# A DLRM tower with three CIN layers: one row of eight gathers for step 0, W1 in ten pieces, step 1's scratch ahead of the diagonal

## The chip, the cores and the metric

One core of a Trainium2 chip runs the whole program. The metric is the time of one execution on the device in microseconds (us); the figure for a kernel is the median of its runs. The engines have short names in the profile: PE is TensorE (PEld its weight loads), DVE is VectorE, ACT is ScalarE, POOL is GpSimd, SP is SyncE, which issues most of the DMAs. Each engine works through its own instructions in order and is held only by semaphores.

## The reference

```python
# ids [512, 39]; 39 tables of 16 columns; f0 [39*39, 128], f1 and f2 [128*39, 128]
e  = stack([tbl_f[ids[:, f]] for f in range(39)], axis=1)      # [512, 39, 16]
xk, outs = e, []
for W in (f0, f1, f2):
    z   = einsum('bfd,bgd->bfgd', e, xk).reshape(b, f * g, d)
    xk  = einsum('bpd,pm->bmd', z, W)                          # x1, x2, x3
    outs.append(xk)
z = concatenate(outs, axis=1).sum(axis=-1)                     # [512, 384]
h = relu(concatenate([z, dense_ctx], 1) @ W_top1 + b_top1)
h = relu(h @ W_top2 + b_top2)
y = h @ W_top3                                                 # [512, 1]
```

## The kernel before

The 512 samples are cut into 64 tiles of 8 samples; one tile is 8 x 16 = 128 columns (sample, then embedding column). Three tiles make a step, so there are 22 steps, 0 to 21, the last with one tile. Four matters follow each other for a step.

*Rows.* POOL gathers the embedding rows, one indirect DMA for each eighth of a step (117 rows: 39 fields x 3 tiles). `gather` does it for steps 1 and later and takes its row numbers from `rows_now`, into which `take_rows` has copied them from `rows_sb`. Step 0 is special. It has `first_gathered`, and a gather of it fetches three samples of one tile; a tile has eight samples, so it takes three gathers with one sample over, nine for the three tiles.

*x1, the first layer.* For steps 1 and later the gathered rows go to a scratch in HBM and come back in two layouts, `x0_rep` and `x0_shifted` (`to_scratch_and_back`, on SP). DVE multiplies the two into seven chunks of pairs (`multiply_pairs`) and PE sums each with W0 (`sum_pairs`). At which chunk of the step before these stand is set by the lists `AT_MULTIPLY...` and `AT_SUM...`, one pair of lists for step 0, one for step 1 and one for the rest. Step 0 does without the scratch: `expand_tile` (DVE) spreads the gathered rows of a tile, `repeat_tile`, `shift_tile` and `tile_rows` (PE) lay them out by matmuls, `multiply_tile` (DVE) and `sum_tile_pairs` (PE) make x1, and `round_tile` (ACT) and `rest_of_tile` (DVE) split it into a rounded part `x1_hi` and the rest `x1_lo`. That is done for tile 0 before anything else, and for tiles 1 and 2 between the chunks of step 0 (`TILE_..._AT`).

*y, the second layer.* For each tile, ten chunks of four fields: `y_chunk` is three matmuls of 512 columns on PE (`x1_hi` with W1 rounded, with W1's rest, and `x1_lo` with W1 rounded) into one of five PSUM banks. ACT (`multiply`) or DVE (`accumulate`) multiplies each chunk by the embeddings; DVE and POOL add up the products into `x2`. A bank is free again when its chunk has been multiplied. In step 0 the chunks are numbered 0 to 29 over its three tiles. W1 (2.5 MB) is loaded by SP in six pieces of 832 columns, and ACT (`round_w1`) and DVE (`rest_of_w1`) split each piece; tile 0's `y_chunk` waits for the pieces that it reads. The first piece is issued at once, the others when the third gather has been handed to the queue (`first_begun`).

*S, the third layer's input.* SP copies a step's `x0_rows` into a block diagonal `x0_diag` (`diag`, eight small DMAs); `make_s` (PE) multiplies it with `x2` and `copy_s` (ACT) moves the result out. Both stand at chunk 8 of the tile that follows.

After step 21 come the third layer and the top layers. `load_later` (SP) fetches their weights, 1.7 MB, in twelve DMAs. At the program's start PE runs `WARM_UP` small matmuls on the identity.

SP's order before is written out by hand:

```python
diag(0, 0, 0)
to_scratch_and_back(1, 1, 0)
diag(1, 1, 0)
to_scratch_and_back(2, 0, 1)
load_later()
diag(2, 0, 1)
to_scratch_and_back(3, 1, 1)
```

Of the kernel before, what the change touches and what calls it, by code (L numbers as in the profile page):

```python
# [34 lines left out]
P = 128  # L35
# [18 lines left out]
FIRST_COLS = FIRST_GATHERS * GROUPS * DIM  # L54
FIRST_IDS = GROUPS * FIRST_GATHERS
WARM_UP = 23
# [51 lines left out]
TILE_SUMS_ON_AT = {7: 1, 17: 2}  # L108

# [22 lines left out]
GATHERS_BEGUN = 4  # L132
GATHERS_AT = [(4, 5), (6,), (7,), (0,), (1, 2), (3,)]
# [7 lines left out]
AT_S = 8  # L141
R1_LATE = 2
# [3 lines left out]
def program(nc, ids, offsets, table, identity, spread, w0_upper, w0_lower, w1, w2, dense, wt1,  # L146
# [4 lines left out]
    with ctx:  # L151
# [62 lines left out]
        by_tile = S_flat[0:GF, 15 * BATCH:15 * BATCH + GROUPS * FIRST_COLS]  # L214
        first_gathered = S_flat[0:GF, 16 * BATCH:16 * BATCH + FIRST_IDS * DIM]
# [33 lines left out]
        ids_loaded, w0_loaded = sem("ids_loaded"), sem("w0_loaded")  # L249
# [12 lines left out]
        first_begun = sem("first_begun")  # L262
# [276 lines left out]
        def _(act):  # L539
# [105 lines left out]
            for i in range(2, W1_PIECES):  # L645
                round_w1(i)
# [575 lines left out]
```

## Time and profile before

| | |
|---|---|
| median of 3 runs | 650.48 us (648.2 to 652.53) |
| the profiled execution, time | 653.0 us |
| its span | 651.2 us |
| PE busy | 634.4 us (97%) |
| DVE, ACT, POOL busy | 560.1, 545.9, 373.2 us |

The span counts from the first instruction to the last; 1.8 us of the execution lie around it. The times of the rows below are us from the span's start. A row of the timeline gives the start, the busy time, the engine, the line, what it writes and reads, how many instructions are merged in the row, and in brackets how long the engine sat idle before it and what ended that. The arrow `<-` in the brackets names the releaser.

### The profile page before, as it was taken

What the parts mean: (1) busy time and instruction counts of PE and PEld (TensorE: products, weight loads), DVE (VectorE), ACT (ScalarE), POOL (GpSimd) and SP (SyncE); (2) the same over time, 40 slices, a digit from 0 to 9 for tenths busy, and PEclk for the clock granted to TensorE, in tenths of its full rate; (3) what the DMA queues carried; (4) which work ended last, traced back from release to release, by engine and by line L of the source; (5) the groups of instructions that cost most, each with busy time, mean ns of one, the idle gap of its engine ahead of it and who ended that gap; (6) DMA issues with size and microseconds to landing.
All of it is one profiled execution on the core that took longest, in us unless ns stands there. A gap on an engine that the chain in (4) does not pass through costs nothing.

```text
span 651.2 us, 13344 instructions
## 1 busy us (share of the span) xinstructions
PE 634.4 (97%) x2679; PEld 488.6 (75%) x2679; DVE 560.1 (86%) x1427; ACT 545.9 (84%) x1908; POOL 373.2 (57%) x332
## 2 busy tenths in 40 slices
PE   5989989999999999999999999999999999999998
PEld 5876667777777777777777777777777777787675
DVE  2876989989889898898899988989889898898993
ACT  1767688998989989899898898988989989899882
POOL 6764685666656666556567565666656666233002
PEclk9999999999999999999999999999999999999999
DMA  6045233031230321302212033031230212200300
GB/s 228 8 104 144 67 96 101 11 94 30 74 99 12 91 52 52 98 11 91 76 29 97 11 91 99 7 96 24 79 99 12 91 39 65 97 5 8 137 2 0
DMA packets 29834, 42.77 MB, mean 66 GB/s; under 512 B 16791, under 2 KB 25628, under 8 KB 27345
## 3 DMA queue, kind: packets, MB, share of 16 engines
q1 hardware_dynamic: 24019, 41.18, 19.9%
q0 software_dynamic: 5664, 1.36, 2.8%
q8 instruction: 7, 0.11, 0.1%
q14 instruction: 14, 0.11, 0.1%
q10 hardware_dynamic: 130, 0.00, 0.0%
HBM read 39.24 MB, written 1.91 MB: 63 GB/s over the span
## 4 chain that ended last, share of the span: by engine, by line
PE 87%; issue 4%; POOL 4%; DVE 2%; ACT 1%; DMA 1%; POOLq 0%; DVEq 0%
PE y_ps L964 20%; PE y_ps L965 20%; PE y_ps L966 20%; PE x_ps L950 13%; PE s_ps L976 5%; POOL acc_g L492 2%; POOL gathered L482 1%; PE y_ps L1103 1%; PE y_ps L1102 1%; PE y_ps L1101 1%; DMA S<-in_table,rows_sb 1%; ACT prod L598 1%; PE x_ps L1049 1%; PE rows_ps L1036 1%; DVE acc_v L788 0%
## 5 line engine op out<-in xcount | busy, mean ns | idle before, releaser
L598 ACT ACTIVATE prod<-y_ps,x_rows 128x128 f32<-128x128 f32 x1216 | 338.5, 391 | 49.1 <-PE y_ps L966 41.1
L964 PE MATMUL y_ps<-w_hi,x_hi 128*128 128x512 f32 (+1 forms) x640 | 308.7, 482 | 1.9 <-DVE acc_v L781 1.0
L492 POOL TENSOR_TENSOR acc_g<-acc_g,prod 128x512 f32<-128x512 f32 x126 | 171.5, 1361 | 171.7 <-ACT prod L598 170.3
L965 PE MATMUL y_ps<-w_lo,x_hi 128*128 128x512 f32 (+1 forms) x640 | 249.5, 390 | 0.0
L966 PE MATMUL y_ps<-w_hi,x_lo 128*128 128x512 f32 (+1 forms) x640 | 249.1, 389 | 0.0
L781 DVE SCALAR_TENSOR_TENSOR acc_v<-y_ps,x_rows,acc_v 128x128 f32<-128x128 f32 x768 | 215.3, 342 | 3.2 <-PE y_ps L966 0.7
L482 POOL DMA_INDIRECT gathered<-in_table,rows_now x168 | 181.3, 1079 | 55.1 <-issue 39.7
L788 DVE TENSOR_TENSOR acc_v<-acc_v,prod 128x512 f32<-128x512 f32 (+1 forms) x192 | 138.6, 722 | 52.4 <-ACT prod L598 51.6
L964 PEld LDWEIGHTS y_ps<-w_hi,x_hi 128*128 128x128 f32 x640 | 120.4, 188 | 45.1 <-DVE acc_v L781 1.7
L965 PEld LDWEIGHTS y_ps<-w_lo,x_hi 128*128 128x128 f32 x640 | 120.7, 189 | 39.8
L966 PEld LDWEIGHTS y_ps<-w_hi,x_lo 128*128 128x128 f32 x640 | 120.2, 188 | 25.6
L950 PE MATMUL x_ps<-pairs,w 117*128 117x384 f32 (+1 forms) x294 | 116.4, 476 | 2.4 <-DVE pairs L707 2.3
L707 DVE TENSOR_TENSOR pairs<-x_rep,x_shifted 117x384 f32<-117x384 f32 (+1 forms) x147 | 88.5, 603 | 2.2 <-DMA x_shifted<-x_scratch 2.2
L598 ACT ACTIVATE acc_v<-y_ps,x_rows 128x128 f32<-128x128 f32 x256 | 73.3, 381 | 8.5 <-PE y_ps L966 8.1
L598 ACT ACTIVATE acc_g<-y_ps,x_rows 128x128 f32<-128x128 f32 x256 | 74.3, 397 | 0.9 <-PE y_ps L966 0.2
L950 PEld LDWEIGHTS x_ps<-pairs,w 117*128 117x128 f32 x294 | 54.8, 189 | 15.0 <-issue 3.6
L803 DVE TENSOR_TENSOR acc_v<-acc_v,acc_g 128x512 f32<-128x512 f32 x64 | 44.0, 688 | 6.7 <-POOL acc_g L492 1.8
L976 PE MATMUL s_ps<-x_diag,x 128*128 128x320 f32 x128 | 45.1, 434 | 1.4 <-DVE x L816 1.4
L577 ACT ACTIVATE S<-s_ps 128x320 f32 (+1 forms) x64 | 29.2, 456 | 13.9 <-PE s_ps L976 11.7
L976 PEld LDWEIGHTS s_ps<-x_diag,x 128*128 128x128 f32 x128 | 24.1, 189 | 8.5 <-issue 1.5
L535 POOL TENSOR_TENSOR s_lo<-prod,s_lo 128x512 fp32r<-128x512 f32 x3 | 4.2, 1438 | 39.1 <-DVE prod L917 39.1
L809 DVE TENSOR_TENSOR acc_v<-acc_v 128x256 f32<-128x256 f32 x64 | 26.5, 414 | 0.0
(120 smaller groups left out, 330.8 us busy)
## 6 DMA issues: line engine op xcount, KB each, us to landing
x_shifted<-x_scratch SPq DMA_DIRECT2D x20, 1228.5 KB
x_rep<-x_scratch SPq DMA_DIRECT2D x21, 175.5 KB
x_diag<-x_rows SPq DMA_DIRECT2D x176, 7.5 KB
gathered<-in_table,rows_now POOLq DMA_INDIRECT x168
S<-in_w SPq DMA_DIRECT2D x6, 416.0 KB, 6.6
w_raw<-in_w SPq DMA_DIRECT2D x1, 1344.0 KB, 7.6
x_scratch<-gathered SPq DMA_DIRECT2D x21, 58.5 KB
w_raw<-in_w SPq DMA_DIRECT2D x1, 960.0 KB, 4.7
```

The lines of the kernel that those rows point to most:

```text
L482: nc.gpsimd.indirect_dma_start(out=gathered[:, par, r * DIM:(r + 1) * DIM], out_offset=None, in_=table, in_offset=bass.IndirectOffsetOnAxi ...
L492: nc.gpsimd.tensor_tensor(acc_g[:, tp, 0:width], acc_g[:, tp, 0:width], prod[:, SLOT[c], 0:width], ALU.add).then_inc(g_op, 1)
L598: last = nc.scalar.activation(into[:, i * CROSS:(i + 1) * CROSS], y_bank(c)[:, i * CROSS:(i + 1) * CROSS], ACT.Copy, scale=x0_rows[:, par, ...
L707: nc.vector.tensor_tensor(pairs[0:rows, buf, 0:width], x0_rep[0:rows, 0:width], shifted, ALU.mult).then_inc(pairs_ready, 1)
L781: nc.vector.scalar_tensor_tensor(lane, y_bank(c)[:, i * CROSS:(i + 1) * CROSS], x0_rows[:, par, t, f:f + 1], lane, ALU.mult, ALU.add).then ...
L788: nc.vector.tensor_tensor(acc_v[:, tp, lanes], acc_v[:, tp, lanes], prod[:, SLOT[c], lanes], ALU.add).then_inc(v_op, 1)
L803: nc.vector.tensor_tensor(acc_v[:, tp, :], acc_v[:, tp, :], acc_g[:, tp, :], ALU.add).then_inc(folded, 1)
L950: mm(out, w0[0:rows, w], pairs[0:rows, buf, 0:width], start=first, stop=final).then_inc(pairs_used, 1)
L964: mm(y, hi, w1_hi[:, w], start=True, stop=False)
L965: mm(y, hi, w1_lo[:, w], start=False, stop=False)
L966: mm(y, lo, w1_hi[:, w], start=False, stop=True).then_inc(y_for_vector if KIND[c] == MULT_V else y_for_scalar, 1)
L976: mm(s_ps[:, 0:SPT * FCOLS], x2[:, tp, :], x0_diag[:, par, t, :], start=True, stop=True).then_inc(s_made, 1)
```

## The change

Step 0's ids are laid out as one row of 24 samples, so that eight gathers fetch them: gathers 0 to 2 hold all of tile 0, 3 to 5 complete tile 1, 6 and 7 tile 2 (`FIRST_PARTS`). The ids of step 0 come by a DMA of their own, ahead of the rest. Steps 1 and 2 gather straight from `rows_sb`, without `take_rows`. W1 comes in ten pieces, one for each chunk, and SP issues the first of them when tile 0's three gathers have landed; five pieces are split ahead of step 0, the others between tile 0's chunks. SP writes step 1's scratch ahead of step 0's diagonal, loads it back after three of the diagonal's eight DMAs, and `load_later` stands after step 3's scratch. `make_s` and `copy_s` of step 0's first two tiles move from chunks 18 and 28 to 25 and 28. The lists for the pairs of steps 1 and 2 and for tile 2's pairs are moved. There are 19 warm-up matmuls in place of 23.

```diff
-W1_PIECES = 6
-W1_COLS = FIELDS * CROSS // W1_PIECES
+W1_BEGUN = 5
-FIRST_GATHERS = -(-SPT // GROUPS)
-WARM_UP = 23
+FIRST_PARTS = [0, 3, 6, SPT]
+WARM_UP = 19
-AT_MULTIPLY_FIRST = [20, 21, 22, 23, 24, 25, 26]
-AT_SUM_FIRST = [22, 23, 24, 25, 26, 27, 28]
-AT_MULTIPLY_SECOND = [5, 6, 8, 10, 12, 14, 17]
-AT_SUM_SECOND = [9, 11, 13, 15, 17, 20, 23]
+AT_MULTIPLY_FIRST = [18, 20, 21, 22, 24, 25, 26]
+AT_SUM_FIRST = [21, 22, 23, 25, 26, 27, 28]
+AT_MULTIPLY_SECOND = [7, 9, 11, 13, 15, 17, 19]
+AT_SUM_SECOND = [10, 13, 15, 17, 19, 21, 24]
+AT_EXPAND = 2
-TILE_PAIRS_AT = {3: 1, 13: 2}
-TILE_PAIRS_ON_AT = {4: 1, 14: 2}
+TILE_PAIRS_AT = {3: 1, 12: 2}
+TILE_PAIRS_ON_AT = {4: 1, 13: 2}
+TAKEN_FROM = 3
+FIRST_DIAG = 3
+FIRST_S_AT = {25: 0, 28: 1}
...
-            sp.dma_start(ids_sb[:, :], ids).then_inc(ids_loaded, 16)
+            sp.dma_start(ids_sb[:, 0:SPT], ids[:, 0:SPT]).then_inc(first_ids_loaded, 16)
             sp.dma_start(identity_sb[:, :], identity).then_inc(identity_loaded, 16)
+            sp.dma_start(ids_sb[:, SPT:STEPS * SPT], ids[:, SPT:STEPS * SPT]).then_inc(
+                ids_loaded, 16)
+            sp.dma_start(spread_sb, spread).then_inc(spread_loaded, 16)
...
-            for i in range(W1_PIECES):
-                if i == 1:
-                    sp.wait_ge(first_begun, 1)
+            for i in range(Y_CHUNKS):
+                cols = w1_piece(i)
+                if i == 0:
+                    sp.wait_ge(first_done[0], FIRST_PARTS[1] * 16)
+                sp.dma_start(w1_raw[:, cols], w1[:, cols]).then_inc(w1_loaded[i], 16)
...
-            diag(0, 0, 0)
-            to_scratch_and_back(1, 1, 0)
+            to_scratch(1, 1, 0)
+            diag(0, 0, 0, range(FIRST_DIAG))
+            back(1, 1, 0)
+            diag(0, 0, 0, range(FIRST_DIAG, SPT))
             diag(1, 1, 0)
             to_scratch_and_back(2, 0, 1)
-            load_later()
             diag(2, 0, 1)
             to_scratch_and_back(3, 1, 1)
+            load_later()
...
+            for t in range(GROUPS):
+                for r in range(FIRST_PARTS[t], FIRST_PARTS[t + 1]):
+                    nc.gpsimd.indirect_dma_start(
+                        out=first_gathered[:, r * DIM:(r + 1) * DIM], out_offset=None, in_=table,
+                        in_offset=bass.IndirectOffsetOnAxis(ap=rows_sb[:, r:r + 1], axis=0),
+                    ).then_inc(first_done[t], 16)
+                if t == 0:
+                    gp.wait_ge(ids_loaded, 16)
+                    nc.gpsimd.tensor_tensor(rows_sb[:, SPT:STEPS * SPT], ...)
...
-                    pe.wait_ge(w1_lo_ready, -(-(c * YF * CROSS + width) // W1_COLS))
+                    pe.wait_ge(w1_lo_ready, c + 1)
```

On POOL, at the program's start, the row numbers (`rows_sb`), the gathers of step 0 (they write `S`, in which `first_gathered` lies) and those of steps 1 and 2 (`gathered`) stand in this order before:

```order
L518 TENSOR_TENSOR rows_sb<-ids_sb,offsets_sb 117x177
L524 DMA S<-in_table,rows_sb 117x16 x9
L469 COPY rows_now<-rows_sb 117x8
L482 DMA gathered<-in_table,rows_now 117x16 x8
L469 COPY rows_now<-rows_sb 117x8
L482 DMA gathered<-in_table,rows_now 117x16 x4
L492 TENSOR_TENSOR acc_g<-acc_g,prod 128x512
```

and now:

```order
L537 TENSOR_TENSOR rows_sb<-ids_sb,offsets_sb 117x8
L543 DMA S<-in_table,rows_sb 117x16 x3
L549 TENSOR_TENSOR rows_sb<-ids_sb,offsets_sb 117x168
L543 DMA S<-in_table,rows_sb 117x16 x5
L501 DMA gathered<-in_table,rows_sb 117x16 x12
L511 TENSOR_TENSOR acc_g<-acc_g,prod 128x512
```

The sum of row numbers is split in 8 and 168 columns, one gather and both copies are gone, and the larger sum stands behind tile 0's gathers.

On ACT, from tile 0's repeated rows (`S<-y_ps`) to the chunks of tile 0, the rounding of W1 (`w_hi<-S`) stands in this order before:

```order
L636 ACTIVATE w_hi<-S 128x832
L560 ACTIVATE S<-y_ps 117x128
L564 ACTIVATE x_rows<-x_ps 128x39
L636 ACTIVATE w_hi<-S 128x832
L571 ACTIVATE x_hi<-x_ps 128x128
L636 ACTIVATE w_hi<-S 128x832 x4
L598 ACTIVATE acc_v<-y_ps,x_rows 128x128 x4
L598 ACTIVATE acc_g<-y_ps,x_rows 128x128 x4
```

and now:

```order
L583 ACTIVATE S<-y_ps 117x128
L587 ACTIVATE x_rows<-x_ps 128x39
L664 ACTIVATE w_hi<-S 128x512 x2
L594 ACTIVATE x_hi<-x_ps 128x128
L664 ACTIVATE w_hi<-S 128x512 x3
L621 ACTIVATE acc_v<-y_ps,x_rows 128x128 x4
L664 ACTIVATE w_hi<-S 128x512
L621 ACTIVATE acc_g<-y_ps,x_rows 128x128 x4
L664 ACTIVATE w_hi<-S 128x512 x2
```

Before, 1664 of W1's 4992 columns are rounded ahead of tile 0's `x_hi` and the rest right behind it; now 1024 are, 1536 follow behind it, and the rest stands between the first chunks' products.

On SP, from step 1's scratch to the loop (`x_scratch<-gathered` writes it, `x_rep` and `x_shifted` load it back), the order before:

```order
L436 DMA x_diag<-x_rows 16x3x40 x8
L406 DMA x_scratch<-gathered 117x128
L406 DMA x_scratch<-gathered 60x128
L415 DMA x_rep<-x_scratch 117x1x384
L424 DMA x_shifted<-x_scratch 117x1x1152
L424 DMA x_shifted<-x_scratch 117x1x1536
```

and now:

```order
L413 DMA x_scratch<-gathered 117x128
L413 DMA x_scratch<-gathered 60x128
L449 DMA x_diag<-x_rows 16x3x40 x3
L424 DMA x_rep<-x_scratch 117x1x384
L433 DMA x_shifted<-x_scratch 117x1x1152
L433 DMA x_shifted<-x_scratch 117x1x1536
L449 DMA x_diag<-x_rows 16x3x40 x13
```

Step 1's scratch is written ahead of all of the diagonal and loaded back after three of its DMAs; the five left join step 1's eight.

## Rows read from the trace of the kernel before

**Rows 1.** Windows of the span: busy time by engine, then PEclk, DMA share, GB/s.

```profile
0.00:20.10 20.10, 12.55 (x78) 12.07 (x78) 5.64 (x9) 4.08 (x7) 13.02 (x17) 0.92 0.56 186
20.10:33.50 13.40, 13.22 (x77) 11.11 (x78) 12.96 (x30) 11.62 (x40) 10.38 (x10) 1.00 0.09 10
201.00:595.00 394.00, 394.00 (x1652) 306.08 (x1651) 351.56 (x938) 352.98 (x1278) 237.04 (x209) 1.00 0.21 59
```

**Rows 2.** Timeline of PE, five idle stretches behind step 0's first chunk.

```profile
38.63 0.91 PE L1049 MATMUL x_ps<-pairs,w 117*128 117x128 f32 x6 [1.11 <-DVE pairs L729]
46.55 0.88 PE L950 MATMUL x_ps<-pairs,w 117*128 117x384 f32 x2 [0.76 <-DVE pairs L707]
66.18 0.88 PE L950 MATMUL x_ps<-pairs,w 117*128 117x384 f32 x2 [1.53 <-DVE pairs L707]
92.05 0.50 PE L964 MATMUL y_ps<-w_hi,x_hi 128*128 128x512 f32 x1 [0.97 <-DVE acc_v L781]
95.50 0.80 PE L976 MATMUL s_ps<-x_diag,x 128*128 128x320 f32 x2 [1.05 <-DVE x L816]
```

**Rows 3.** Timeline of POOL, program's start.

```profile
3.33 0.47 POOL L518 TENSOR_TENSOR rows_sb<-ids_sb,offsets_sb 117x177 int32<-117x177 int32 x1 [2.89 <-DMA ids_sb<-in_ids]
4.13 1.16 POOL L524 DMA_INDIRECT S<-in_table,rows_sb  x1 [0.32 <-POOL rows_sb L518]
6.89 1.86 POOL L524 DMA_INDIRECT S<-in_table,rows_sb  x1 [0.30 <-issue]
16.78 0.20 POOL L469 COPY rows_now<-rows_sb 117x8 int32<-117x8 int32 x1
```

**Rows 4.** DMA issues: the gathers issued at 6.89 and 15.78, us to landing.

```profile
S<-in_table,rows_sb POOLq DMA_INDIRECT x1, 6.4
...
S<-in_table,rows_sb POOLq DMA_INDIRECT x1, 2.4
```

**Rows 5.** Timeline of DVE, tile 0's expansion.

```profile
13.36 0.31 DVE L716 TENSOR_TENSOR S<-S 117x144 f32<-117x144 f32 x1 [5.47 <-DMA S<-in_table,rows_sb]
```

**Rows 6.** Timeline of PE, tile 0's layout, first chunk, tile 1's layout.

```profile
13.81 0.45 PE L1029 MATMUL y_ps<-S 117*117 117x128 f32 x2 [3.39 <-DVE S L716]
15.31 2.04 PE L1036 MATMUL rows_ps<-S 117*117 117x128 f32 x8
20.16 0.47 PE L964 MATMUL y_ps<-w_hi,x_hi 128*128 128x512 f32 x1 [0.74 <-ACT x_hi L571]
24.34 1.04 PE L1036 MATMUL rows_ps<-S 117*117 117x128 f32 x8
```

**Rows 7.** Windows of half a us: PE busy, PEclk, DMA share, GB/s.

```profile
14.50:15.00 0.50, 0.50 (x4) 0.50 0.22 15
```

**Rows 8.** Timeline of ACT, tile 0's rounding to tile 2's rows.

```profile
19.46 0.28 ACT L571 ACTIVATE x_hi<-x_ps 128x128 fp32r<-128x128 f32 x1 [2.86 <-PE x_ps L1049]
19.64 3.25 ACT L636 ACTIVATE w_hi<-S 128x832 fp32r<-128x832 f32 x4
27.14 0.22 ACT L564 ACTIVATE x_rows<-x_ps 128x39 f32<-128x39 f32 x1
```

**Rows 9.** DMA issues of L383, W1's six pieces.

```profile
DMA to landing us min/median/max: 5.4/6.6/8.1
```

**Rows 10.** Timeline of SP's DMA issues, steps 0 to 2.

```profile
27.52 5.22 SPq L436 DMA_DIRECT2D x_diag<-x_rows  x8
55.70 0.83 SPq L424 DMA_DIRECT2D x_shifted<-x_scratch  x1
84.08 0.84 SPq L424 DMA_DIRECT2D x_shifted<-x_scratch  x1
```

**Rows 11.** Timeline of DVE, first pair of steps 2 and 3.

```profile
65.48 0.56 DVE L707 TENSOR_TENSOR pairs<-x_rep,x_shifted 117x384 f32<-117x384 f32 x1 [2.19 <-DMA x_shifted<-x_scratch]
92.25 0.55 DVE L707 TENSOR_TENSOR pairs<-x_rep,x_shifted 117x384 f32<-117x384 f32 x1
```

**Rows 12.** Windows of one us, columns as in rows 1.

```profile
90.00:91.00 1.00, 1.00 (x5) 0.55 (x3) 0.73 (x2) 1.00 (x5) 0.82 (x2) 1.00 0.42 136
```

More of the change, by code:

```diff
@@ L254, in program @@
         rep_ready = sem("rep_ready")
-        w1_loaded = [sem(f"w1_loaded{i}") for i in range(W1_PIECES)]
+        w1_loaded = [sem(f"w1_loaded{i}") for i in range(Y_CHUNKS)]
         mlp_loaded = sem("mlp_loaded")
         w2_loaded = [sem(f"w2_loaded{i}") for i in range(len(W2_LOADS) - 1)]
-        rows_known = sem("rows_known")
+        first_rows_known, rows_known = sem("first_rows_known"), sem("rows_known")
         rows_taken = sem("rows_taken")
@@ L394, in load_later, with to_scratch @@
                     sp.dma_start(dense_raw[rows, :], dense).then_inc(mlp_loaded, 16)
[L396 removed]
+            def to_scratch(s, par, pair):
                 sp.wait_ge(gather_done[par], gathers_to(par, pair))
@@ L407, in to_scratch_and_back, with back @@
                         scratch_written[par], 16)
+            def back(s, par, pair):
                 sp.wait_ge(scratch_written[par], writes_to(par, pair))
@@ L425, in to_scratch_and_back, with diag @@
                         x0_first_loaded if first and begin == 0 else x0_loaded, 16)
-            def diag(s, par, pair):
+            def to_scratch_and_back(s, par, pair):
+                to_scratch(s, par, pair)
+                back(s, par, pair)
+            def diag(s, par, pair, samples=range(SPT)):
                 sp.wait_ge(rows_copied, tile_parts(s))
@@ L433, in diag @@
                 sp.sem_inc(sp_waits_over, 1)
-                for b in range(SPT):
+                for b in samples:
                     rows = slice(b * DIM, (b + 1) * DIM)
@@ L470, in take_rows @@
                     rows_now[:, par, :],
-                    rows_sb[:, bass.ds(s * SPT + FIRST_IDS - SPT, SPT)]).then_inc(rows_taken, 1)
+                    rows_sb[:, bass.ds(s * SPT, SPT)]).then_inc(rows_taken, 1)
             def gather(s, par, pair, which):
-                gp.wait_ge(rows_taken, s)
+                begun = isinstance(s, int) and s < TAKEN_FROM
+                if not begun:
+                    gp.wait_ge(rows_taken, s - TAKEN_FROM + 1)
                 wait(gp, transposed, s - 2)
@@ L503, in step @@
                                 for of, which in FIRST_GATHERS_AT[s][at]:
-                                    if which[0] == 0:
+                                    if which[0] == 0 and of >= TAKEN_FROM:
                                         take_rows(of, of % 2, of // 2)
@@ L642, in _ @@
             copy_tile_rows(0)
+            round_w1(0)
             round_w1(1)
             round_tile(0)
-            for i in range(2, W1_PIECES):
+            for i in range(2, W1_BEGUN):
                 round_w1(i)
@@ L710, in expand_tile @@
             def expand_tile(t):
-                dve.wait_ge(first_done[t], FIRST_GATHERS * 16)
-                shape = [GF, FIRST_GATHERS, GROUPS, DIM]
-                into = by_tile[:, t * FIRST_COLS:(t + 1) * FIRST_COLS]
-                rows = first_gathered[:, t * FIRST_GATHERS * DIM:(t + 1) * FIRST_GATHERS * DIM]
+                begin, end = FIRST_PARTS[t], FIRST_PARTS[t + 1]
+                dve.wait_ge(first_done[t], (end - begin) * 16)
+                shape = [GF, end - begin, GROUPS, DIM]
+                into = by_tile[:, begin * FIRST_COLS:end * FIRST_COLS]
+                rows = first_gathered[:, begin * DIM:end * DIM]
                 nc.vector.tensor_tensor(
-                    into.rearrange("p (g j d) -> p g j d", g=FIRST_GATHERS, j=GROUPS),
+                    into.rearrange("p (g j d) -> p g j d", g=end - begin, j=GROUPS),
                     rows.rearrange("p (g d) -> p g d", d=DIM).unsqueeze(2).to_broadcast(shape),
@@ L873, in _ @@
             expand_tile(1)
-            for i in range(3, W1_PIECES):
+            for i in range(3, W1_BEGUN):
                 rest_of_w1(i)
-            expand_tile(2)
             run_steps(dve, step)
@@ L1006, in step @@
                                 sum_pairs(s + 1, 1 - par, sums_at(s).index(at))
-                        if c == AT_S:
+                        if is_first(s):
+                            if at in FIRST_S_AT:
+                                make_s(s, par, pair, FIRST_S_AT[at])
+                        elif c == AT_S:
                             if t > 0:
@@ L1178 @@
     ids[:BATCH] = x["ids"]
-    first = np.minimum(np.arange(FIRST_GATHERS)[:, None] * GROUPS + np.arange(GROUPS), SPT - 1)
-    first = ids[:SPS].reshape(GROUPS, SPT, FIELDS)[:, first]
-    first = first.transpose(3, 2, 0, 1).reshape(GF, FIRST_IDS)
+    first = ids[:SPS].reshape(SPT, GROUPS, FIELDS).transpose(2, 1, 0).reshape(GF, SPT)
     ids = ids.reshape(STEPS, GROUPS, SPT, FIELDS)[1:].transpose(3, 1, 0, 2).reshape(GF, -1)
```

72 lines of the change are left out of this document (37 added, 35 removed).

## The prediction

> **What bounds the kernel now.** I read the table of windows first, because a share over the whole span hides stages with different limits. In [rows 1] the reader sees that from 201 to 595 us PE is busy for all of 394.00 us, with DVE at 351.56 and ACT at 352.98. So the loop is bound by PE's own work, none of which the change touches, and whatever start it has is kept to the end. In the first 20.1 us PE does only 12.55 us of work, part of it warm-up. Second I read the timeline of PE for idle time behind step 0's first chunk: there are five stretches over 0.5 us, of 1.11, 0.76, 1.53, 0.97 and 1.05 us, each waiting for DVE [rows 2]. Together they are 5.42 us, and none follows before the third layer. The change can therefore act in three places: the 20 us ahead of the first chunk, tile 0's chunks, and those five stretches.
>
> **The change part by part.** The sum is made against the profiled execution, 653.0 us with a span of 651.2; the median of the three runs is 650.48, so 2.5 us come off the end.
>
> *Tile 0's gathers.* POOL starts when the ids have landed, at 3.33, takes 0.47 for 177 columns and issues the first gather at 4.13 and the third at 6.89, 2.76 later [rows 3]. Eight columns are what the copy of 117x8 also has, 0.20 us [rows 3]. With the same 0.32 between, the first gather stands at 3.85 and the third at 6.6. The third needed 6.4 us to land while W1 was being loaded; the last of step 0, issued at 15.78 with the DMA engines nearly idle, needed 2.4 [rows 4]. W1 now waits for these gathers, and W0 is the only large load before them, so I take 2.4 to 2.5 and tile 0's rows at 9.1. Before, the expansion started at 13.36 and DVE had waited 5.47 for it [rows 5]. That is 4.3 us gained. The bounds are the landing times: with 6.4 the rows come at 13.0, a gain of 0.4; below 2.4 nothing was seen.
>
> The Trainium skill has a rule against this (DMA: Bandwidth & Descriptors, section "Queues, rings and completion order"): each DMA engine serves the queue rows that have work in turn, a packet at a time, so that a gather would not have to wait for everything SP has queued. By that rule holding W1 back would buy little, which is the third rival below; the 6.4 against 2.4 us of [rows 4] speak against it here.
>
> *The layout of tile 0.* PE had been idle for 3.39 us when it began at 13.81 [rows 6], and by 14.5 the granted clock was 0.50, which is 1.2 of 2.4 GHz [rows 7]. The eight matmuls at 15.31 took 2.04 us; the same eight for tile 1 at 24.34 took 1.04 [rows 6]. The warm-up had ended at 10.42 (13.81 less 3.39). Its 23 matmuls took no more than 0.3 us each, since 23 such end there and begin about when the ids land at 3.3; four fewer end it near 9.4, so that PE now goes from the warm-up into the layout with almost no idle time. I expect the clock to stay up, and take the 1.0 us of that row pair. The bounds are 0 and 1.5, since the other matmuls of the layout were slow too. The first chunk, at 20.16 [rows 6], moves to 14.9.
>
> *W1.* Now the other side. Before, ACT had two of six pieces done ahead of `x_hi` at 19.46 and did the other four in 3.25 us behind it [rows 8], 0.81 each. Now eight pieces of 512 columns follow. In proportion to the columns they cost 0.50 each, 4.0 together; at the price of a whole old piece 6.5. So ACT loses between 0.75 and 3.25 us, and I take 1.2, nearer the proportional end because 512 columns are nearer to 832 than to none. ACT runs without a gap from there to the copy of tile 2's rows at 27.14 [rows 8], on which tile 1's sums hang, so this delay is on the path; DVE's rests go beside it. The pieces must also have landed: they took 5.4 to 8.1 us each with a queue in front of them [rows 9]. Issued from 9.2 on into an empty queue they should come from about 12 on, every 0.7 us; ACT needs the first two by 14. Behind SP's new wait stand only W1 and step 1's scratch, for which sixteen gathers at 1.38 (half of 2.76) must be out, near 26. Tile 1's gathers, the last of them issued near 11, now run beside W1 and could take 6.4 us to land, to 17, some 2 us behind the first chunk. DVE wants them about 1 us behind it; I count nothing for that, and its worst is 1 us.
>
> Up to here: 4.3 + 1.0 - 1.2 = 4.1 us.
>
> *Step 0's stalls.* The 1.11 at 38.63 ends with tile 2's pairs, which stood behind an accumulation that waits for ACT's product. With the list moved by one chunk the pairs come ahead of it, and the wait goes whole. The 0.76 at 46.55 is step 1's first pair, which stood behind the merge of tile 1. It now stands at chunk 18 and its sum one chunk earlier, and ACT no longer copies S there; some wait is left between the first sums, so I count 0.4. The scratch for it, which SP writes ahead of 5.22 us of diagonal [rows 10], is there in time, since POOL is ahead by a gather and two copies. The matmuls and copies of S are only moved. Sum 5.6.
>
> *Step 1's stall.* PE waits 1.53 at 66.18 for the first pair of step 2 [rows 2], and DVE waits 2.19 for its load until 65.48 [rows 11]. That load was issued at 55.70 [rows 10] with `load_later` right behind it, and took 9.8 us. Without that company, for step 3, it was issued at 84.08 [rows 10] and the DMA engines were still moving 136 GB/s in the us from 90 [rows 12] and almost nothing after, so some 6.5 us. With the pair two chunks later as well, the wait goes: 1.5, sum 7.1.
>
> *Step 2.* `load_later` now follows step 3's load, which by the same 9.8 us lands at 93.9 in the old times, while DVE took that pair at 92.25 [rows 11]. DVE loses 1.6 us there. PE's own wait of 1.05 at 95.50 covers most of that, so I count 0.4 lost, with 0 and 1.6 as ends. The stretches of 0.97 and 1.05 I leave as they are; if both went it would be 2.0 more. Sum 6.7. The twelve DMAs hold SP for some 6 us after that; the next thing in its queue is step 3's diagonal, which waits for step 2's rows and for matmuls of S about as long.
>
> The profiled execution would go to 646.3, the median to 650.5 - 6.7 = **643.8 us**, 1.0% below.
>
> **The rivals.** *W1 paces tile 0.* If W1 in ten pieces lands no faster than it did, counted from the issue (5.4 us for the first, 8.1 for the last [rows 9]), the second piece comes near 15.0. ACT rounds two pieces ahead of `x_hi`, which would then stand at 15.6 instead of 14.2, and the fifth comes near 19. Some 3 us go, and the time is 646.8. For it: 2.5 MB start 6 us later than they did. Against: W0 and the first piece were queued in front of the others then.
>
> *The load merely moves its stall.* Step 2 loses the whole 1.6, and its own stretches stay: 645.0. For it: the same two transfers meet, and the pair is wanted earlier in step 2 than in step 1. Against: PE waits in that place anyway.
>
> *Holding W1 back buys nothing.* If 6.4 us is what the third gather needs for other reasons, the rows come at 13.0, PE is idle as before and its clock falls: 0.4 - 1.2 + 1.5 + 1.5 - 0.4 = 1.8, and 648.7. The two gathers of [rows 4] speak against it.
>
> *The clock falls in tile 0.* PE waits in pieces while ACT and DVE catch up. If the granted clock went to 0.50 in the stretch that was 20.1 to 33.5, PE's 13.22 us of work there [rows 1] would double. The gain of 6.7 is used up when half of it has run at the low level, and with all of it the time is 650.5 - 6.7 + 13.2 = 657.0, slower than before. Against: the clock stood at 1.00 through that stretch with ACT and DVE nearly as busy, and the only fall seen came after 3.39 us of idle PE.
>
> **How the numbers follow.** The forecast has 0.54, with a range of its own from 641.2 (both stretches of step 2 gone, 0.5 more from the clock) to 645.5 (rounding at 2 instead of 1.2, tile 1's gathers late). W1 as pacer has 0.20, the moved stall 0.13, the useless wait 0.08, the low clock 0.05. The range that leaves out no more than 2 in 10 goes from 641.0 to 648.3, which takes in the rivals down to the useless wait's edge. About 1%, 6.5 us, is what a measurement of this kernel can tell from no change; the forecast lies on that border. Some six tenths of its chance lie below 644.0, 0.33, and a little of the moved stall's, 0.05: faster by over 1% 0.38, within 1% 0.57, slower 0.05.
>
> **What would show it.** Tile 0's expansion near 9.1 and the first chunk near 14.9 show the fill; the granted clock there 1.00. The copy of tile 2's rows, at 27.14 before, near 23 shows what W1 costs; ACT waiting for W1's load ahead of `x_hi` shows the first rival. No idle PE at tile 2's sums and at step 2's first sum show the two stalls gone. DVE waiting for `x_shifted` in step 2 shows the moved one. The prediction is wrong if the gathers land later than 10.4, or if PE waits at step 2's sums for longer than the 2.0 us it did.

## The result and the profile after

The changed kernel took 647.74 us in the median of 22 runs (644.57 to 651.5) against 650.83 for the kernel before, a ratio of 0.9939 (95% interval 0.9923 to 0.9956). Timed twice more on other chips the ratio was 0.9891 (0.9854 to 0.9927) and 0.9909 (0.9878 to 0.9941). So it is faster, by 3 to 6 us of 650 by the medians and 4 to 7 by the ratios: 0.6% in the first comparison, 1.1% and 0.9% in the others, so on which side of 1% it lies is not settled. The profiled execution took 646.51 us with a span of 644.7, 6.5 below that of before.

The timeline of PE after the change, columns as in [rows 2]: the layout of tile 0, the first chunk, the layouts of tiles 1 and 2, step 1's first sum, step 1's first chunk, and two places in step 2.

```profile
9.18 0.45 PE L1064 MATMUL y_ps<-S 117*117 117x128 f32 x2 [0.40 <-DVE S L745]
14.19 0.47 PE L996 MATMUL y_ps<-w_hi,x_hi 128*128 128x512 f32 x1 [0.74 <-ACT x_hi L594]
17.36 0.42 PE L1057 MATMUL x_ps<-S 117*128 117x39 f32 x2 [0.85 <-DVE S L745]
21.76 0.42 PE L1057 MATMUL x_ps<-S 117*128 117x39 f32 x2 [0.78 <-DVE S L745]
40.72 0.88 PE L982 MATMUL x_ps<-pairs,w 117*128 117x384 f32 x2 [1.39 <-DVE pairs L735]
52.43 0.47 PE L996 MATMUL y_ps<-w_hi,x_hi 128*128 128x512 f32 x1 [0.15 <-issue]
86.50 0.91 PE L982 MATMUL x_ps<-pairs,w 117*128 117x384 f32 x2 [1.37 <-DVE pairs L735]
89.03 0.80 PE L1008 MATMUL s_ps<-x_diag,x 128*128 128x320 f32 x2 [0.92 <-DVE x L845]
```

The layout comes 4.63 us earlier than in [rows 6], with 0.40 us of idle PE ahead of it instead of 3.39, and the first chunk 5.97 earlier. The waits of 1.11 and 1.53 [rows 2] are gone; that of 0.76 has become 1.39, and in step 2 PE waits for 1.37 and 0.92 where it waited for 0.97 and 1.05. New are the waits of 0.85 and 0.78 ahead of the layouts of tiles 1 and 2. Step 1's first chunk stood at 56.91 before, and is 4.48 earlier.

DVE's timeline: tile 0's and tile 1's expansion, the first pair of steps 1 and 3.

```profile
8.73 0.31 DVE L745 TENSOR_TENSOR S<-S 117x144 f32<-117x144 f32 x1 [5.83 <-DMA S<-in_table,rows_sb]
...
17.00 0.31 DVE L745 TENSOR_TENSOR S<-S 117x144 f32<-117x144 f32 x1 [1.51 <-DMA S<-in_table,rows_sb]
...
40.02 0.56 DVE L735 TENSOR_TENSOR pairs<-x_rep,x_shifted 117x384 f32<-117x384 f32 x1 [1.20 <-DMA x_shifted<-x_scratch]
...
85.56 0.89 DVE L735 TENSOR_TENSOR pairs<-x_rep,x_shifted 117x384 f32<-117x384 f32 x1 [1.11 <-DMA x_shifted<-x_scratch]
```

ACT's timeline: W1's first two pieces, `x_hi`, W1's fourth and fifth piece, tile 2's rows.

```profile
11.78 1.26 ACT L664 ACTIVATE w_hi<-S 128x512 fp32r<-128x512 f32 x2 [1.03 <-DMA S<-in_w]
13.49 0.28 ACT L594 ACTIVATE x_hi<-x_ps 128x128 fp32r<-128x128 f32 x1 [0.45 <-PE x_ps L1084]
...
14.52 0.63 ACT L664 ACTIVATE w_hi<-S 128x512 fp32r<-128x512 f32 x1 [0.24 <-DMA S<-in_w]
15.44 0.63 ACT L664 ACTIVATE w_hi<-S 128x512 fp32r<-128x512 f32 x1 [0.29 <-DMA S<-in_w]
...
22.72 0.33 ACT L587 ACTIVATE x_rows<-x_ps 128x39 f32<-128x39 f32 x1
```

Tile 2's rows stand at 22.72 for 27.14 [rows 8], 4.42 earlier: 1.55 of the 5.97 are gone again by then. Next come the window of the layout and the first chunk, with columns as in [rows 1] (its granted clock is 1.00), and W1's time to landing (5.4/6.6/8.1 in [rows 9]):

```profile
9.00:14.00 5.00, 3.99 (x32) 3.67 (x32) 3.18 (x6) 2.25 (x6) 4.13 (x3) 1.00 0.85 246
```

```profile
DMA to landing us min/median/max: 3.1/5.1/6.0
```

### The profile page after: what moved, and what is told of

The parts are those of the page before. It is cut to its first block, busy times and chain, and to the rows that moved or that the text cites. A ratio compares the mean times of both kernels' runs of the same rounds, so it can differ in the third digit from the quotient of the medians.

```text
span 644.7 us, 13355 instructions
## 1 busy us (share of the span) xinstructions
PE 631.3 (98%) x2671; PEld 485.6 (75%) x2671; DVE 560.6 (87%) x1431; ACT 548.0 (85%) x1912; POOL 370.2 (57%) x330
## 4 chain that ended last, share of the span: by engine, by line
PE 89%; POOL 3%; ACT 2%; DMA 2%; DVE 1%; issue 1%; SPq 1%; POOLq 0%; DVEq 0%; ACTq 0%
PE y_ps L997 21%; PE y_ps L996 21%; PE y_ps L998 21%; PE x_ps L982 14%; PE s_ps L1008 5%; POOL gathered L501 2%; POOL S L543 1%; ACT prod L621 1%; PE y_ps L1138 1%; PE y_ps L1137 1%; PE y_ps L1136 1%; DMA x_shifted<-x_scratch 1%; DVE acc_v L817 0%; PE y_ps L1143 0%; DMA gathered<-in_table,rows_sb 0%
## 5 line engine op out<-in xcount | busy, mean ns | idle before, releaser
L501 POOL DMA_INDIRECT gathered<-in_table,rows_now x152 | 162.3, 1068 | 48.7 <-issue 28.8
L817 DVE TENSOR_TENSOR acc_v<-acc_v,prod 128x512 f32<-128x512 f32 (+1 forms) x192 | 135.7, 707 | 49.7 <-ACT prod L621 49.0
```

Source lines behind the costliest of these rows:

```text
L501: nc.gpsimd.indirect_dma_start(out=gathered[:, par, r * DIM:(r + 1) * DIM], out_offset=None, in_=table, in_offset=bass.IndirectOffsetOnAxi ...
L817: nc.vector.tensor_tensor(acc_v[:, tp, lanes], acc_v[:, tp, lanes], prod[:, SLOT[c], lanes], ALU.add).then_inc(v_op, 1)
```

## The experiments

All kernels start from the changed one unless said otherwise. The ratio is to the kernel before on the same chip. "Runs at 1.000" are those whose mean granted clock on TensorE was 1.000. The last three columns are of the profiled execution: when step 1's first chunk began (us from the span's start), the time from there to the span's end, and which load of pairs the later layers' weights stand beside.

| kernel | median us (runs) | ratio, interval | runs at 1.000 | chunk of step 1 | from there | weights beside |
|---|---|---|---|---|---|---|
| before | 650.83 (22) | 1 | 12 of 64, three chips | 56.91 | 594.3 | step 2's |
| after | 647.74 (22) | 0.9939, 0.9923-0.9956 | 12 of 22 | 52.43 | 592.3 | step 3's |
| a1_after_again | 646.07 (6) | 0.9891, 0.9854-0.9927 | 4 of 6 | 52.04 | 593.4 | step 3's |
| e1_warm27 | 647.56 (7) | 0.9919, 0.9886-0.9952 | 4 of 7 | 52.68 | 593.6 | step 3's |
| e2_w1_at_once | 649.63 (12) | 0.9967, 0.9942-0.9992 | 1 of 12 | 55.70 | 590.8 | step 3's |
| e3_load_back | 645.59 (6) | 0.9900, 0.9863-0.9937 | 5 of 6 | 52.01 | 590.2 | step 2's |
| e4_fill_only | 650.14 (12) | 0.9981, 0.9956-1.0006 | 4 of 12 | 52.78 | 593.2 | step 2's |
| e5_rest_only | 650.86 (12) | 0.9984, 0.9956-1.0011 | 1 of 12 | 56.84 | 595.6 | step 3's |
| e6_later_waits | 644.09 (6) | 0.9889, 0.9852-0.9925 | 6 of 6 | 52.01 | 590.2 | none |
| e8_warm15 | 647.25 (12) | 0.9924, 0.9895-0.9953 | 7 of 12 | 52.55 | 596.6 | step 3's |
| a2_after_third | 648.49 (6) | 0.9909, 0.9878-0.9941 | 3 of 6 | 52.97 | 594.9 | step 3's |
| e9_wait_sum22 | 644.80 (5) | 0.9874, 0.9849-0.9898 | 3 of 5 | 53.19 | 589.2 | none |
| e10_rest_wait | 648.20 (6) | 0.9926, 0.9897-0.9956 | 2 of 6 | 54.00 | 592.3 | none |
| e11_before_load_wait | 650.68 (12) | 0.9976, 0.9949-1.0002 | 3 of 12 | 56.70 | 591.3 | none |

The kernels a1 and e1 to e3 ran on one chip, e4 to e8 on a second, the others on a third. The kernel before, measured beside them, had medians of 652.02 (18 runs), 651.88 (29) and 652.55 us (17) there.

**a1_after_again.** No edit. 

> The changed kernel unaltered, as the yardstick for the runs beside it and for a second profile. Theory: the median stands about 3.5 us below the kernel before (ratio near 0.994), and the runs fall into two kinds, those at a granted clock of 1.000 near 646.5 and those at 0.997 or less near 648.5. The second profile shows the same milestones within 0.3 us (expansion near 8.7, first chunk near 14.2, step 1's first chunk near 52.4). Rival: the milestones themselves scatter by a microsecond or more with the gathers' landings, and the clock has nothing to do with the spread of the runs.

Timeline of PE (the warm-up), of DVE (step 3's first pair) and the window from 90 to 91 us (PE busy, PEclk, DMA share, GB/s):

```profile
3.16 7.19 PE L1092 MATMUL y_ps<-identity_sb 117*117 117x117 f32 x38 [3.16 <-DMA identity_sb<-in_identity]
```

```profile
85.96 0.56 DVE L735 TENSOR_TENSOR pairs<-x_rep,x_shifted 117x384 f32<-117x384 f32 x1 [1.90 <-DMA x_shifted<-x_scratch]
```

```profile
90.00:91.00 1.00, 1.00 (x5) 0.50 0.10 8
```

The profiled run is one of those below 1.000, and this is what it lost, and where: DVE waits 1.90 us for step 3's load, PE behind it, and then the granted clock goes to 0.50, the 1.2 GHz level, in a stretch where the first profile kept 1.00. The milestones of the fill do scatter by 0.9 us at the first chunk (15.13 for 14.19), since the same 38 warm-up records took 7.19 us; at tile 2's rows it is 0.2. The median is 6.0 us below the kernel before on this chip, not 3.5.

**e1_warm27.** 

> 27 warm-up matmuls in place of 19. In the changed kernel's profile the last 0.5 us of the warm-up take some 7 of its records, so 16 more last about 1.1 us; 0.40 of them fill the idle time ahead of the layout, and 0.7 delay it. Theory (the clock is lost in some runs because PE sits idle between warm-up and layout): every run now shows 1.000, the 1.7 us that the runs at 0.997 lose come back in half of them, and the median is 0.2 to 1.0 below the changed kernel's. Rival (the clock falls elsewhere, at the waits of 0.7 to 0.85 us in tile 0, or by chance): half of the runs still show 0.997 and the median is 0.7 above it.

```diff
-WARM_UP = 19
+WARM_UP = 27
```

It came out 1.5 us above the changed kernel on that chip, with 3 of 7 runs below 1.000: the rival, at twice its price; 0.6 us of it stand at step 1's first chunk. The profile has a first chunk at 15.80 and the fall again in step 2:

```profile
90.00:91.00 1.00, 1.00 (x4) 0.50 0.02 7
```

So in this profile it was not a gap ahead of the layout that cost the clock.

**e2_w1_at_once.** 

> SP's wait for tile 0's gathers is taken out, so that W1's ten pieces are issued right behind W0. Theory (a gather that shares the DMA engines with W1 lands late): the third gather takes over 5 us instead of 2.4, tile 0's expansion moves from 8.7 to 11.5 or later, PE is idle for 3 us ahead of the layout and its clock falls there as before; against that the waits of 0.85 and 0.78 us for tiles 1 and 2 go. Together 2 to 4 us slower than the changed kernel, near the kernel before (ratio 0.998 to 1.000). Rival (gathers are served in turn beside W1, so holding W1 back buys nothing): the expansion stays within 1 us of 8.7, W1 comes earlier, and the time is 0.5 to 1.5 us below the changed kernel's.

```diff
-                if i == 0:
-                    sp.wait_ge(first_done[0], FIRST_PARTS[1] * 16)
```

DVE's expansion, PE's layout and the window from 14.5 us:

```profile
12.24 0.31 DVE L742 TENSOR_TENSOR S<-S 117x144 f32<-117x144 f32 x1 [9.34 <-DMA S<-in_table,rows_sb]
```

```profile
12.70 0.45 PE L1061 MATMUL y_ps<-S 117*117 117x128 f32 x2 [3.35 <-DVE S L742]
```

```profile
14.50:15.00 0.50, 0.50 (x4) 0.50 0.07 16
```

3.6 us slower than the changed kernel: the gathers, issued at the same times, are there at 12.24 instead of 8.9, and PE, 3.35 us idle, goes to the 1.2 GHz level. Step 1's first chunk stands at 55.70 for a1's 52.04, so holding W1 back makes 3.7 of the 4.9 us that a1 had gained there on the kernel before. What follows speaks for care with step 2. The later weights stand behind step 3's load here too, yet DVE takes that pair without a wait, PE waits only 0.43 us in step 2, and the time from step 1's chunk on is 590.8:

```profile
90.80 0.80 PE L1005 MATMUL s_ps<-x_diag,x 128*128 128x320 f32 x2 [0.43 <-DVE x L842]
```

**e3_load_back.** 

> The twelve DMAs of the later layers' weights go back to where they stood, behind the load of step 2's pairs and ahead of its diagonal. Theory (their move only shifts a stall): DVE waits for step 2's pairs again, 1 to 1.5 us near 60, PE waits there for less than the 1.53 of before since the sum stands later in the list, and the waits of 1.37 and 0.92 us of step 2 shrink; the time is within 0.5 us of the changed kernel's. Rival (the place of the load is worth the whole stall): 1.0 to 1.6 us slower than the changed kernel.

```diff
             to_scratch_and_back(2, 0, 1)
+            load_later()
             diag(2, 0, 1)
             to_scratch_and_back(3, 1, 1)
-            load_later()
```

```profile
60.68 0.88 PE L982 MATMUL x_ps<-pairs,w 117*128 117x384 f32 x2 [0.23 <-DVE pairs L735]
```

Within 0.5 us of the changed kernel in the median, as the theory said. DVE waits 0.60 for step 2's pair at 59.97, PE 0.23, with the weights beside that load again: the list alone has taken 1.3 of the 1.53 us of [rows 2]. And step 2 is free of waits over 0.15 us, and its clock stays at 1.00; in the profile the stretch from step 1's first chunk on is 3.2 us shorter than in a1. So by these profiles the move of the weights was not needed for step 1 and cost time in step 2; the medians can't tell 0.5 us.

**e4_fill_only.** 

> The start of the changed kernel alone (eight gathers, W1 in ten pieces behind them, 19 warm-up matmuls); the lists, SP's order behind W1 and the place of S are those of before. Theory (the gain is made of two parts that add): the fill's 4.1 us stay and the stalls' 2.6 are missing, so about 4 us below the kernel before and 2 to 3 above the changed kernel (ratio near 0.994 to 0.995); PE waits again for over 1 us at step 2's first sum. Rival (an earlier start only makes the later waits longer): within 1.5 us of the kernel before.

```diff
-AT_MULTIPLY_FIRST = [18, 20, 21, 22, 24, 25, 26]
+AT_MULTIPLY_FIRST = [20, 21, 22, 23, 24, 25, 26]
...
-FIRST_S_AT = {25: 0, 28: 1}
+FIRST_S_AT = {18: 0, 28: 1}
```

The other lists and SP's order go back in the same way. PE's timeline:

```profile
34.48 0.91 PE L1082 MATMUL x_ps<-pairs,w 117*128 117x128 f32 x6 [1.12 <-DVE pairs L756]
...
42.41 0.88 PE L980 MATMUL x_ps<-pairs,w 117*128 117x384 f32 x2 [0.76 <-DVE pairs L733]
...
52.78 0.47 PE L994 MATMUL y_ps<-w_hi,x_hi 128*128 128x512 f32 x1 [0.16 <-issue]
...
61.82 0.88 PE L980 MATMUL x_ps<-pairs,w 117*128 117x384 f32 x2 [1.32 <-DVE pairs L733]
```

In the profile the fill's 4.1 us stand at step 1's first chunk (52.78 for 56.91), and the old waits of 1.11, 0.76 and 1.53 are there again as 1.12, 0.76 and 1.32. The median gained 1.7 us alone, against the 4 of the theory: the rival's figure, though not by its mechanism in the profile. 8 of its 12 runs are below 1.000; the profiled one is not among them, so where those lose the clock was not seen.

**e5_rest_only.** 

> The kernel before with the other part alone: the lists of pairs, step 1's scratch ahead of the diagonal, the later layers' weights behind step 3's load, S of step 0 at chunks 25 and 28. Theory (the parts add): 1.5 to 3 us below the kernel before (ratio 0.9955 to 0.998), with PE's waits of 1.11 and 1.53 us gone. Rival (the moved load gives the stall back in step 2, with a fall of the clock): within 1 us of the kernel before, and DVE waits for step 3's pairs.

The reverse of e4: lists, S and SP's order on the kernel before. The median is 1.0 us below before, and not told from nothing. The profile is the rival's: DVE waits for step 3's pair, PE behind it for 1.94 us, and the clock is at 0.50 from 94 to 99.

```profile
91.28 0.56 DVE L720 TENSOR_TENSOR pairs<-x_rep,x_shifted 117x384 f32<-117x384 f32 x1 [2.01 <-DMA x_shifted<-x_scratch]
```

**e6_later_waits.** 

> The changed kernel with one wait more on SP: the twelve DMAs of the later layers' weights are issued only when the load of step 3's pairs has landed. Theory (those DMAs slow the load beside them, DVE gets its pair late, PE waits, and in some runs its clock falls there): DVE's wait of 1.1 to 1.9 us for step 3's pair near 85.6 goes, with it PE's 1.37 and 0.92 us and the low clock near 88 to 92; 1.5 to 3 us below the changed kernel, ratio 0.988 to 0.991, the profile's granted clock 1.000 from 30 us on. Rival (the load is slow by itself and PE's waits in step 2 come from DVE's own work): the waits stay, within 0.7 us of the changed kernel.

```diff
+            sp.wait_ge(x0_loaded, loads_to(3))
             load_later()
```

The first of `load_later` on SP, PE at tile 2 and at step 1's first sum, and the window from 90 us:

```profile
83.91 1.34 SPq L397 DMA_DIRECT2D wt_sb<-in_wt  x3
```

```profile
21.81 0.42 PE L1058 MATMUL x_ps<-S 117*128 117x39 f32 x2 [1.12 <-DVE S L746]
...
40.35 0.88 PE L983 MATMUL x_ps<-pairs,w 117*128 117x384 f32 x2 [1.02 <-DVE pairs L736]
```

```profile
90.00:91.00 1.00, 1.00 (x6) 1.00 0.46 120
```

All six runs are at 1.000 and within 1.7 us of each other. PE waits once more, 0.32 us at 60.76, and in step 2 not for over 0.15 us. From step 1's first chunk on it is 2.1 to 4.7 us shorter than the three profiles of the changed kernel. Against e8 on the same chip, which differs from the changed kernel only in the warm-up, the median is 3.2 lower. The theory holds, at its upper end, on this chip; the changed kernel itself did not run there, and on a1's chip its ratio was as low (0.9891 there, 0.9889 here).

**e8_warm15.** 

> 15 warm-up matmuls in place of 19. In the second profile of the changed kernel the warm-up ran at some 5 records per us until 9.5 and ended at 10.35, 1.4 us after tile 0's rows were laid out by DVE; in the first it sped up at 6.2 and ended at 8.8. Theory (the warm-up itself is last ahead of the layout in the runs where it speeds up late): layout at 9.2 to 9.4, median 0.3 to 1.2 us below the changed kernel's. Rival (a shorter warm-up leaves PE idle or slow ahead of the layout, and its matmuls run at the low speed for longer): the layout's matmuls take twice as long, the first chunk is at 15 or later, and the median is equal or up to 1.5 us above.

```diff
-WARM_UP = 19
+WARM_UP = 15
```

The timeline of PE, ACT's rounding of W1's fifth piece, and the window from 90 us:

```profile
9.15 0.45 PE L1064 MATMUL y_ps<-S 117*117 117x128 f32 x2 [1.11 <-DVE S L745]
...
89.83 1.65 PE L982 MATMUL x_ps<-pairs,w 117*128 117x384 f32 x2 [4.11 <-DVE pairs L735]
```

```profile
15.09 0.63 ACT L664 ACTIVATE w_hi<-S 128x512 fp32r<-128x512 f32 x1 [0.21 <-DMA S<-in_w]
```

```profile
90.00:91.00 1.00, 1.00 (x3) 0.50 0.83 286
```

The layout is at 9.15 and the first chunk at 14.15, as the theory said, and it gives little: tile 2's rows stand at 22.40, where a1 with a first chunk 0.98 later has 22.93. In the first profile of the changed kernel ACT waits for W1's fourth and fifth piece and then runs from 16.0 us to tile 2's rows without a gap, W1's rounding among its products. With the same first chunk, W1's fifth piece is there 0.35 us earlier here (15.09 for 15.44), and tile 2's rows 0.32 earlier (22.40 for 22.72): W1 is the path there. The median is 4.6 us below the kernel before, inside the spread that the changed kernel has on the other chips, so whether it is better by the theory's 0.3 to 1.2 us was not measured. This profile also has the largest wait of all for step 3's pair, 4.11 us of PE, and the clock at 0.50 behind it.

**a2_after_third.** 

> The changed kernel unaltered, beside the others on this chip. Theory: some runs wait 1 to 2 us for step 3's pairs, and some of those lose the clock there; median near 646.5 to 648, runs spread over 4 us or more, several at a granted clock of 0.997 or less. Rival (its spread comes from the chip or the hour): its runs lie as close together as those of the kernel with the later weights held back, within 2 us.

```profile
86.55 0.56 DVE L735 TENSOR_TENSOR pairs<-x_rep,x_shifted 117x384 f32<-117x384 f32 x1 [1.59 <-DMA x_shifted<-x_scratch]
```

The median is 648.49, the spread 6.5 us, and 3 of 6 runs are below 1.000; DVE waits 1.59 for step 3's pair and the clock is at 0.50 from 89 to 95. On this chip e9's runs lie within 2.4 us. The theory holds.

**e9_wait_sum22.** 

> The kernel with the later weights held back until step 3's load has landed, and the sums of step 1's first three pairs one chunk later, as in the kernel before. Theory (PE waits there only because the pair is multiplied just ahead of its sum): PE's wait of 1.02 us at 40.35 goes whole, 0.7 to 1.0 us below the kernel with the wait alone, near 643.2, all runs at 1.000. Rival (the pair is late for DVE, and what follows is bound by DVE): the wait moves to the next sum or to step 1's first chunk, and the time stays within 0.3 us.

```diff
-AT_SUM_FIRST = [21, 22, 23, 25, 26, 27, 28]
+AT_SUM_FIRST = [22, 23, 24, 25, 26, 27, 28]
```

with e6's wait. PE's timeline and the window from 24 us:

```profile
22.39 0.42 PE L1058 MATMUL x_ps<-S 117*128 117x39 f32 x2 [1.67 <-DVE S L746]
...
53.19 0.47 PE L997 MATMUL y_ps<-w_hi,x_hi 128*128 128x512 f32 x1 [0.16 <-issue]
```

```profile
24.00:25.00 1.00, 1.00 (x3) 0.50 0.00 1
```

The wait at step 1's first sum is gone and has not moved to a later one. DVE had no wait for the load here either, since the scratch was written from 27.17. That it is the list all the same is seen beside e1: its scratch was as early (27.48), DVE had no wait, and PE waited 0.82 with the sum at 21. In this profile the clock fell to 0.50 in tile 0, behind an idle PE of 1.67 us, which hides the gain at step 1's chunk; by medians (644.80 here, 644.09 for e6, on different chips) the sum's chunk can't be told from nothing, and two of its five runs are at 0.997 where the theory had all at 1.000. It is 3.7 us below the changed kernel on the same chip and has the lowest ratio of all; the two intervals still overlap by 0.002.

**e10_rest_wait.** 

> The kernel before with the lists, step 1's scratch, S, and the later weights behind step 3's load as in the changed kernel, and these weights held back until that load has landed. Theory (the part without the fill lost its worth only to that load): 2.5 to 4.5 us below the kernel before (ratio 0.993 to 0.996), 1.5 to 3 below the same part without the wait, no wait of DVE for pairs of steps 2 and 3, and no run below a granted clock of 0.997, which the layout of tile 0 still costs. Rival (the lists are worth nothing): the ratio stays at 0.998.

```profile
87.08 0.95 DVE L721 TENSOR_TENSOR pairs<-x_rep,x_shifted 117x384 f32<-117x384 f32 x1 [1.06 <-DMA x_shifted<-x_scratch]
```

The kernel of e5 with e6's wait. The median is 4.4 us below before, inside the theory's band, so the lists and SP's order seem to be worth something once that load is out of the way. Its profile is no clean witness: the start, the same as in e5, came 2.8 us earlier there (first chunk at 18.07 for 20.89, and no fall of the clock in the layout). And it does not bear out the rest: DVE still waits 1.06 us for step 3's load, and PE 1.37 and 0.91 as in the changed kernel's first profile, though nothing of the weights was beside that load (its last DMA was issued at 77.61, the weights' first at 86.97, 9.4 us later), and the DMA engines moved only 36, 41 and 20 GB/s in the three us from 84. One run is at 0.994. So a late load has another cause too, which no run here shows.

**e11_before_load_wait.** 

> The kernel before with one thing altered: the later layers' weights are issued when the load of step 3's pairs has landed, in place of behind step 2's load. Theory (most of what the part without the fill gives is this load's place): PE's wait of 1.53 us at 66.18 goes or falls below 0.5, and the falls of the clock behind it too; 1.5 to 3 us below the kernel before (ratio 0.9955 to 0.998). Rival (the lists give it): within 0.7 us of the kernel before.

```diff
             to_scratch_and_back(2, 0, 1)
-            load_later()
             diag(2, 0, 1)
             to_scratch_and_back(3, 1, 1)
+            sp.wait_ge(x0_loaded, loads_to(3))
+            load_later()
```

on the kernel before.

```profile
65.11 0.88 PE L951 MATMUL x_ps<-pairs,w 117*128 117x384 f32 x2 [0.66 <-DVE pairs L708]
```

PE waits 0.66 for the 1.53 of [rows 2]: with the old list, the weights are 0.87 us of that stall. DVE still waits 1.33 for the load without them, so PE's wait did not fall below 0.5 as the theory had it. The median is 1.9 us below before, with an interval that just takes in no change: the theory's figure for the time, not proved.

## Why the prediction came out as it did

The forecast was 643.8 us, the measured median 647.74: inside the range of 641.0 to 648.3, and on the side of the 1% border that had most of the chance, but outside the forecast's own range (641.2 to 645.5; its terms give 641.3 to 645.6). By the number alone it lies nearer to the rivals at 646.8 and 648.7 than to the forecast, though neither of them is what happened, as the terms show. One of the prediction's own signs of being wrong did come: PE waited 2.29, 2.28 and 2.42 us in step 2 in the three profiles of the changed kernel, and 2.02 before.

As a sum against the profile of before, 653.0, the 6.7 us stand against 6.5, 5.8 and 3.3 in these three profiles (646.51, 647.18, 649.74). That the first comes so near is luck: it has 4.4 at the fill, 0.1 at step 0's stalls and 2.0 at steps 1 and 2, where 4.1, 1.5 and 1.1 were counted.

*The fill was right, 4.1 against 4.42, 4.21 and 4.37 at tile 2's rows.* The gathers landed as taken (expansion 8.73 for 9.1), and e2 shows that holding W1 back does most of it. By the rule of the Trainium skill that the prediction weighed (DMA: Bandwidth & Descriptors, section "Queues, rings and completion order") the gathers would have been served in turn beside W1 and the third rival would have come; e2's 12.24 speaks against that use of it. Inside the sum two sizes were off and cancelled: in the first profile the first chunk came 5.97 earlier, not 5.3, and 1.55 were then given back, not 1.2. From `x_hi` to tile 2's rows ACT took 7.68 us before. Where W1 was there in time it now took 8.50 (a1, 14.43 to 22.93) and 8.49 (e1, 15.10 to 23.59), so rounding ten pieces costs 0.8, near the proportional end. In the first profile it took 9.23, mostly because ACT waited 0.24 and 0.29 for W1's fourth and fifth piece. That is the mechanism of the first rival, at half a us and not 3; its sign, ACT's wait of 1.03 ahead of `x_hi`, cost nothing, since `x_hi` then waited 0.45 for PE. So a first chunk before some 15 us gains little (14.19 and 15.13 end 0.21 apart at tile 2's rows), and a later one is paid in full (e1 is 0.67 behind a1, and 0.66 at tile 2's rows). Of the 1.0 us for the clock in the layout some 0.3 was thus left, an estimate from these pairs. Tile 1's gathers landed at 17.0, as the working feared. PE waited 0.85 us behind them, but ACT had no gap there, so tile 2's rows did not move.

*Step 0's stalls failed: 1.5 counted; 0.1, 0.7 and -0.4 came* in the three profiles (step 1's first chunk is 4.48, 4.87 and 3.94 earlier, against the gain at tile 2's rows). The wait of 1.11 went, as told. But the 0.76 became 1.39, 0.84 and 1.40. The step that failed is "its sum one chunk earlier" at a gain of 0.4, and that the scratch "is there in time": DVE waited 1.20 and 1.21 for `x_shifted` in the first and the third. The scratch was written from 30.41, 29.28 and 30.27 and not near 26, since the sixteenth gather went out at 27.86 in the first profile. In e4, with the old order on SP, it was written at 29.08, so it was not the diagonal that held it. In a1 and e1, where DVE had no wait for the load, PE still waited 0.84 and 0.82; in e9, with the sum at 22, not at all.

*Step 1's stall was right*: no wait over 0.15 us for step 2's pair in any profile of the changed kernel. Which of its two reasons did it is another matter. With the old list the weights are 0.87 of the 1.53 (e11); with the new list no difference shows (PE waits 0.23 with them in e3, 0.32 without them in e6). So the list was enough. The 6.5 us for a load without that company were too few: step 3's took 7.1 to 7.6 and once 9.4.

*Step 2 had the right mechanism and too small a size.* 0.4 was counted, with 0 and 1.6 as ends. DVE's wait for step 3's pair, the sign of the moved stall, was 1.11, 1.90 and 1.59. What the moved weights cost is read against e6: 592.3, 593.4 and 594.9 from step 1's chunk on, against 590.2 with the weights held back (and 590.2 in e3), so 2.1, 3.2 and 4.7 us. It is not so in every run, as e2's 590.8 shows. PE's waits there are 2.3 to 2.4 us in all three. In a1 and a2 the rest goes by the clock, at 0.50 for some 3 and 7 us behind them; every such us is worth up to half a us of PE's work, as the eight matmuls of [rows 6] took 2.04 us there for 1.04. The prediction looked for a falling clock in tile 0 alone. It fell there only in e9, from 23.0 to 26.4, behind 1.67 us of idle PE. The net of steps 1 and 2, 1.1 in the sum, measured 2.0, 0.9 and -0.6.

*From the profile to the median.* The 6.7 were taken off 650.48, though they came from an execution 2.5 above it, with that execution's stalls. Over 34 runs of the changed kernel on three chips 19 are at 1.000 with a median of 646.1, and 15 below with 648.7; the profile of the change happened to be of the first kind.

What stays open: e4 and e5 together gained 2.7 us by medians, the whole change 3 to 6, and their intervals are too wide to say whether the parts add. And it isn't known what decides whether the clock falls in step 2. The first profile kept 1.00 after waits of 1.37 and 0.92 us; e1 fell after 1.36 and 0.91.

## What to carry to other kernels

A block of transfers that nobody needs soon, issued right behind a load that an engine will wait for, can cost more than the wait that shows in one profile. With a single wait on the load's semaphore ahead of the block, the medians were 3.2 and 3.7 us lower (e6 beside e8, e9 beside a2; each pair differs in one thing more, the warm-up or a list), e10's ratio is 0.006 below e5's, and in e6 the runs no longer scatter. How much of this is the wait's is not settled, since the changed kernel's own ratio was between 0.989 and 0.994. Leaving the block where it stood, with the list moved, gave the same profile behind step 1's chunk without any wait (e3): see first whether the consumer can come later. Before an early stage is shortened further, look what the engine behind it needs; here W1's pieces, not yet landed, took back most of what a first chunk earlier than 15 us had gained. Where runs of a kernel differ by more than the effect, take several profiles and compare them stage by stage.

## What was not expected of the hardware

The warm-up's speed. PE's rows counted 4 to 5 of its records in each half us from 3.5 on (not in each us, as the expectation of e8 has it) and 7 to 8 later, with the granted clock shown as 1.00 throughout; the change came near 6.2 us in the first profile of the changed kernel and near 9.5 in a1, so the same 38 records took 5.66 and 7.19 us.

The load of step 3's pairs. From the issue of its last DMA to DVE's use it took 9.3, 10.2 and 10.4 us with the weights behind it, and 9.7, 10.6 and 10.7 in e1, e5 and e8; in e2 no more than 8.9, since DVE came later. To the weights' issue, which waited for it, it took 7.4 (e6), 7.6 (e9), 7.1 (e11) and once 9.4 (e10). The Trainium skill (DMA: Bandwidth & Descriptors, section "Two DMAs through the same engine are not ordered") says that descriptors of one queue start in order on an engine, though pipelined; by the order of starting alone, what is queued behind a load would not slow it. In most of these rows the load with company takes some 2 to 3 us longer, but e10's 9.4 shows that company is not the only cause. For step 2's pairs the rows do not tell them apart: 9.2, 9.6 and 9.8 with the weights behind the load (e3, e4, before), and 9.3 (e6), 8.9 (e11) and at most 8.5 (the changed kernel) without.
